# The global attention's slot in another order: two tiles' scores in a row, products with V behind the mask, then the output

**Trace summary.** How to read it: one execution, slowest core, us unless ns; L and a number is a source line. 1 busy time by engine, 2 the same in 40 slices (tenths; PEclk the granted TensorE clock), 3 DMA queues, 4 the chain that set the end, 5 groups by cost and what they waited for, 6 DMA issues and landing times.

```text
span 1547.8 us, 40438 instructions
## 1 busy us (share of the span) xinstructions
PE 1341.3 (87%) x15456; PEld 1025.9 (66%) x15520; DVE 1121.0 (72%) x2252; ACT 1056.1 (68%) x2301; POOL 1208.6 (78%) x1224
## 2 busy tenths in 40 slices
PE   3899999999999999867888888959779998889686
PEld 2576767666666666656777777747567776777565
DVE  2677777777777777757788788737468888788466
ACT  2687777777777777636667667739457777677487
POOL 2586979797979787977888788937578888888477
PEclk7999999999999999989999999979889999999798
DMA  6487787877777777814444544320024545553301
GB/s 173 86 150 140 138 138 137 137 137 137 137 138 137 137 139 136 154 29 69 102 78 77 79 78 73 80 53 14 1 49 80 75 77 74 82 84 74 63 15 55
DMA packets 502139, 147.57 MB, mean 95 GB/s; under 512 B 481554, under 2 KB 493372, under 8 KB 501948
## 3 DMA queue, kind: packets, MB, share of 16 engines
q1 hardware_dynamic: 498858, 144.20, 52.1%
q10 hardware_dynamic: 3090, 0.78, 0.2%
HBM read 8.40 MB, written 2.10 MB: 7 GB/s over the span
## 4 chain that ended last, share of the span: by engine, by line
POOL 24%; PE 15%; issue 6%; ACT 4%; DMA 4%; DVE 3%; SPq 1%; POOLq 0%; ACTq 0%; DVEq 0%
POOL lparts L568 6%; POOL work L586 5%; DMA lpt<-lparts 4%; POOL work L604 4%; POOL work L574 3%; PE bank L309 2%; PE quad L1563 2%; PE bank L311 2%; PE bank L310 2%; POOL big L643 1%; PE bank L1583 1%; PE bank L1611 1%; PE quad L309 1%; DVE mid L1031 1%; PE quad L310 1%
## 5 line engine op out<-in xcount | busy, mean ns | idle before, releaser
L476 POOL TENSOR_TENSOR parts<-prob,parts 128x1280 f16<-128x1280 f32 x128 | 336.6, 2630 | 94.7 <-ACT parts L707 79.3
L731 ACT ACTIVATE prob<-quad,negmax 128x128 f32<-128x128 f32 (+3 forms) x512 | 242.2, 533 | 58.6 <-DVE negmax L1037 48.7
L1037 DVE TENSOR_REDUCE negmax<-quad 128x2 f32<-128x256 f32 (+3 forms) x256 | 210.5, 822 | 95.3 <-PE quad L1447 94.0
L707 ACT ACTIVATE mid<-bank 128x512 fp32r<-128x512 f32 x192 | 115.3, 601 | 163.3 <-PE bank L311 86.8
L1563 PEld LDWEIGHTS quad<-big 64*128 64x128 f32 x3072 | 176.3, 188 | 27.1 <-issue 27.1
L1444 PE MATMUL quad<-mid 64*128 64x128 f32 (+3 forms) x1536 | 188.4, 350 | 1.1 <-ACT prob L731 0.9
L1563 PE MATMUL quad<-big 64*128 64x128 f32 x3072 | 185.3, 274 | 0.0
L568 POOL TENSOR_TENSOR lparts<-lprob,lparts 128x512 f16<-128x512 f32 x128 | 148.5, 1161 | 25.5 <-ACT lparts L707 25.5
L309 PEld LDWEIGHTS wide<-va_hi,pt 128*128 128x128 f16 x1280 | 116.9, 98 | 61.3 <-DMA pt<-parts 40.1
L1031 DVE TENSOR_TENSOR mid<-bank,mid 128x512 fp32r<-128x512 f32 x192 | 131.9, 687 | 33.1 <-ACT mid L707 30.7
L586 POOL TENSOR_TENSOR work<-work 128x1024 f32<-128x1024 f32 x64 | 152.8, 2388 | 0.2
(11 more groups left out here) (209 smaller groups left out, 3766.1 us busy)
## 6 DMA issues: line engine op xcount, KB each, us to landing
vsh<-lva SPq DMA_DIRECT2D x112, 130.0 KB, 2.4
pt<-parts SPq DMA_TRANSPOSE x128, 5.0
lpt<-lparts SPq DMA_TRANSPOSE x128, 3.1
out<-xf SPq DMA_DIRECT2D x8, 256.0 KB, 2.3
stage<-in_L_ffn_wqkv SPq DMA_DIRECT2D x2, 768.0 KB
hs<-xf SPq DMA_DIRECT2D x10, 127.0 KB
hs<-xf ACTq DMA_DIRECT2D x6, 127.0 KB
stage<-in_L_ffn_w SPq DMA_DIRECT2D x2, 341.0 KB
```

The lines of the kernel that those rows point to most:

```text
L476: pool.tensor_tensor(parts[g % 3][:, SCORES:], prob[g % 4][:, :], parts[g % 3][:, 0:SCORES], ALU.subtract).then_inc(p_lo, 1)
L731: ex = act.activation(prob[(2 * q + e) % 4][:, SO[j]:SO[j] + SW[j]], bank[2 * (n % 2) + e][:, 0:SW[j]], ACT.Exp, bias=negmax[:, q % 2, j, ...
L1037: dve.tensor_reduce(negmax[:, q % 2, j, :], two[:, :, 0:SW[j]], AX.X, ALU.max, negate=True).then_inc(s_max, 1)
```

**Old kernel.**

| | before |
|---|---|
| median of 3 runs | 1554.22 us (1553.38 to 1554.25) |
| the profiled execution's own time | 1549.64 us |
| its span in the profile | 1547.8 us |
| PE busy | 1341.3 us (87% of the span) |
| POOL busy | 1208.6 us (78%) |
| DVE busy | 1121.0 us (72%) |
| ACT busy | 1056.1 us (68%) |

**Reference program.**

```python
def _L0_attn_ref(x, w_q, w_k, w_v, w_o):
    q = jnp.einsum('ntc,hdc->nhtd', x, w_q)
    k = jnp.einsum('ntc,hdc->nhtd', x, w_k)
    v = jnp.einsum('ntc,hdc->nhtd', x, w_v)
    a = jnp.einsum('nhtd,nhsd->nhts', q, k) / jnp.sqrt(dk)
    a = jnp.where(mask, -jnp.inf, a)          # causal
    a = jax.nn.softmax(a, axis=-1)
    y = jnp.einsum('nhts,nhsd->nthd', a, v)
    return y.reshape(...) @ w_o

x = x + _layernorm(_L0_attn_ref(_layernorm(x), ...))
x = x + _layernorm(_L0_ffn_ref(_layernorm(x), ...))   # two layers, local attention and feed-forward
```

**Modification.** The instructions and their number stay; their order in the slot changes on four engines. On TensorE the scores of tiles 1 and 2 stand in a row, the first head's product with V stands directly behind the mask of tile 2 and ahead of the output product, the second head's directly behind the mask of tile 3, and the queries of a later pair come last. ScalarE cuts the first head's probabilities at the start of the slot and the second head's ahead of the exponentials of tile 1. VectorE norms the first head later, and takes the maxima of tile 0 ahead of the statistics. GpSimd copies the second head's last 512 columns first, and the next pair's first-head columns at the end of the slot.

```diff
--- before.py
+++ after.py
@@ -511,11 +511,9 @@
             first_norm(0, range(NT))
             for p in ASLOTS:
                 for q in pair_at(p, -1):
+                    a_high(2 * q + 1)
                     a_low(2 * q)
-                    a_high(2 * q + 1)
                     a_low(2 * q + 1)
-                for q in pair_at(p, 0):
-                    a_high(2 * q)
                 if p == -1:
                     first_root(1)
                     first_norm(1, range(NT))
@@ -539,6 +537,8 @@
                     add_back(b - 1)
                 if 0 <= b < BATCH - 2 and s == 7:
                     first_norm(b + 2, (2, 3))
+                for q in pair_at(p, 0):
+                    a_high(2 * q)
 
             def a_last_norm(step):
 
@@ -943,26 +943,27 @@
 
             a_turned(("x", 0))
             for p in ASLOTS:
+                for q in pair_at(p, -1):
+                    a_high(2 * q)
+                for q in pair_at(p, 1):
+                    a_qk(q, 0)
                 for use in turned_v(p):
                     a_turned(use)
-                for q in pair_at(p, 1):
-                    a_qk(q, 0)
                 for q in pair_at(p, -1):
-                    a_high(2 * q)
+                    a_high(2 * q + 1)
                 for use in turned_x(p):
                     a_turned(use)
                 for q in pair_at(p, 0):
                     a_exp(q, 1)
+                for use in turned_back(p):
+                    a_tail(use[1])
                 for q in pair_at(p, 1):
                     a_qk(q, 1)
-                for q in pair_at(p, -1):
-                    a_high(2 * q + 1)
+                for q in pair_at(p, 0):
+                    a_exp(q, 2)
                 for use in turned_y(p):
                     a_turned(use)
-                for use in turned_back(p):
-                    a_tail(use[1])
                 for q in pair_at(p, 0):
-                    a_exp(q, 2)
                     a_exp(q, 3)
                 for q in pair_at(p, 1):
                     a_exp(q, 0)
@@ -1303,24 +1304,20 @@
                     column_ahead(1)
                 for q in pair_at(p, 0):
                     a_max(q, 1)
-                for use in turned_v(p):
-                    a_turned(use)
                 for q in pair_at(p, 1):
                     a_qk(q, 0)
-                for q in pair_at(p, -2):
-                    a_norm(2 * q)
-                for use in turned_x(p):
+                for use in turned_v(p):
                     a_turned(use)
                 for q in pair_at(p, 0):
                     a_max(q, 2)
-                b, s = divmod(p, PAIRS)
+                for use in turned_x(p):
+                    a_turned(use)
+                for q in pair_at(p, -2):
+                    a_norm(2 * q)
                 if p == -1:
                     dve.wait_ge(s_x, 16)
                     n_at = a_stats(n_step, n_at, a_tile(x1, 1), stats0)
                     dve.wait_ge(xh_ready, NT)
-                    n_at = a_aggregate(n_step, n_at, stats0, mv0)
-                if s == 2 and 0 <= b < BATCH - 2:
-                    n_at = a_stats(n_step, n_at, a_tile(x1, b + 2), stats0)
                     n_at = a_aggregate(n_step, n_at, stats0, mv0)
                 for q in pair_at(p, 1):
                     a_qk(q, 1)
@@ -1328,22 +1325,25 @@
                     a_max(q, 3)
                 for use in turned_y(p):
                     a_turned(use)
+                for q in pair_at(p, 1):
+                    a_max(q, 0)
                 for use in turned_back(p):
                     a_turned(use)
+                for q in pair_at(p, -2):
+                    a_norm(2 * q + 1)
                 b, s = divmod(p, PAIRS)
                 if s == 4 and 1 <= b < BATCH:
                     if b >= 2:
                         dve.wait_ge(e_norm, 9 * b - 9)
                     e_at = a_stats(e_step, e_at, lambda j: bk[:, j, :], stats)
                     e_at = a_aggregate(e_step, e_at, stats, mv)
+                if s == 2 and 0 <= b < BATCH - 2:
+                    n_at = a_stats(n_step, n_at, a_tile(x1, b + 2), stats0)
+                    n_at = a_aggregate(n_step, n_at, stats0, mv0)
                 if s == 0 and 2 <= b <= BATCH:
                     dve.wait_ge(e_norm, 9 * b - 13)
                     e_at = a_stats(e_step, e_at, a_tile(x1, b - 2), stats)
                     e_at = a_aggregate(e_step, e_at, stats, mv)
-                for q in pair_at(p, 1):
-                    a_max(q, 0)
-                for q in pair_at(p, -2):
-                    a_norm(2 * q + 1)
                 if 0 <= p - WEIGHTS_AT < NT:
                     attention_table(0, 2 * (p - WEIGHTS_AT))
                     attention_table(0, 2 * (p - WEIGHTS_AT) + 1)
@@ -1708,30 +1708,29 @@
                     a_turned(use)
                 for q in pair_at(p, 0):
                     a_scores(q, 1)
+                    a_scores(q, 2)
+                for q in pair_at(p, -2):
+                    a_pv(2 * q)
                 for q in pair_at(p, -4):
                     a_out(q)
                 if p == PAIRS_A + 3:
                     b_qk(0, 0)
-                for q in pair_at(p, -2):
-                    a_pv(2 * q)
                 for use in turned_x(p):
                     a_turned(use)
-                for q in pair_at(p, 0):
-                    a_scores(q, 2)
                 for q in pair_at(p, 1):
                     a_qk(q, 1)
                 for use in turned_y(p):
                     a_turned(use)
                 for q in pair_at(p, 0):
                     a_scores(q, 3)
+                for q in pair_at(p, -2):
+                    a_pv(2 * q + 1)
+                for q in pair_at(p, 1):
+                    a_scores(q, 0)
                 for q in pair_at(p, 2):
                     a_qk(q, 0)
                 for use in turned_back(p):
                     a_turned(use)
-                for q in pair_at(p, -2):
-                    a_pv(2 * q + 1)
-                for q in pair_at(p, 1):
-                    a_scores(q, 0)
                 if p == PAIRS_A:
                     b_five(("x", 0))
             for l in range(DEPTH):
```

**Forecast.** The prediction took TensorE's list to bound the slot; 17 us of waits for transposes and 9 us of format switches come off, 26 us together: 1554 - 26 = 1528 us, range 1508 to 1547 us.

**After the run.** The kernel now needs 1.6% less time.

The kernel takes 1528.03 us (median of 4 runs, 1527.24 to 1528.84) where the kernel before takes 1553.8 us. The ratio is 0.9839, with a 95% interval of 0.9822 to 0.9856: 25.8 us less. The profiled execution took 1528.84 us, its span is 1527.0 us.

A forecast was written before the change was run, and what follows sets the result against it.

The forecast's parts named there:

- its two terms: Off TensorE's path in 64 slots: 17 us of waits for transposes and 9 us of format switches, together 26 us.
- TensorE's list bounds the slots: In the global attention, PE busy 151.79 of 160 us sets the slot's time; 64 full slots take about 575 us.
- The prediction's slot of 8.99 us: One slot, from the V projection's weights to the next slot's, 409.08 - 400.09 us; 64 make about 575 us.
- The wait of the products with V for their transposed probabilities: On TensorE, 0.27 us a slot was taken as gone through ScalarE's earlier cut: 64 x 0.27 = 17 us.
- Two returns from 16-bit to f32 products less in a slot: On TensorE, six returns a slot become four, two times 0.07 us, 0.14 us a slot, or 9 us.
- The way to the other side: Tile 3's scores find banks taken, 0.7 us a slot, about 1573 us; chance of slower by over 0.2%: 0.13.

**Why the prediction was right.**

The prediction said 1528 us, and 1528.03 us was measured. Its mechanisms hold: TensorE's list, the late transposes and the returns to f32. That the time agrees so closely is luck: its two terms, 26 us together, measured 19.0 us, and terms that it did not have made up the rest.

**TensorE's list bounds the slots.** The prediction took this from TensorE being busy for 151.79 of 160 us. That held in both kernels. The stretch from the first to the last full-width scores, 63 slots, went from 598.8 to 576.8 us, of which 553.0 us before and 545.0 us after are work, counted as the matmuls and the least distance between neighbouring blocks of them; the rest is waits, 45.8 us before and 31.7 us after. At the end of the changed stage 24.8 us are gained, of 25.8 us in the whole time; the first full-width scores come 45.6 - 42.0 = 3.6 us sooner, and the 63 slots give 22.0 us. The bound has little room around it: with the new lists on TensorE and VectorE alone TensorE's work fell by 7.0 us and the time not at all, as TensorE then waited for ScalarE. The prediction's slot of 8.99 us, read from one slot, is below the mean of 9.50 us; its sum does not use it.

**The wait of the products with V for their transposed probabilities, taken as gone, for 17 us.** The mechanism was right and the size too large: it went from 23.3 to 12.3 us, so 11.0 us. Two errors stand in the 17 us, and partly cancel. The wait was read as 0.27 us a slot from a view that counts from the estimated ends of matmuls, while by starts it was 23.3 / 63 = 0.37 us. And it was taken as gone because the transpose was thought to start earlier by more than the longest wait of 1.0 us, while just over half of it stays: 7.8 of the 12.3 us fall on the first head's product of two of the eight pairs in a sequence, the second and the last. Why these are left was not tried. That the second head's earlier cut (ScalarE's copy of the high parts, which GpSimd's subtraction needs) is part of the cause was shown by putting that cut alone back behind the copy of the keys: GpSimd's subtraction waited for it again, the products' wait went back up to 22.9 us, and the kernel took 1543.05 us, 15.0 us more than with the whole change. A rival, that the earlier cut matters by letting the exponentials go sooner, fell in that run, where the scores waited 4.4 us, against 3.7 us with the whole change. The first head's cut, ahead of which GpSimd had lost 68.2 of its 94.7 us before the change, was not moved by itself; and with TensorE's and VectorE's new lists alone, where the slots were stretched by another wait, the products waited only 6.9 us without any earlier cut, so the wait hangs on the length of the slot as well. From 300 to 500 us GpSimd's subtraction no longer waits for ScalarE's cut (20.1 us before), and GpSimd waits 15.6 us for the transposes to free its buffers instead.

**Two returns from 16-bit to f32 products less in a slot, for 9 us.** That held: the work fell by 8.0 us. With the output product and the later queries put back ahead of the products with V, which makes six returns again, the work rose by 9.2 us, the three matmuls of the V projection went from 0.46 to 0.55 us from first to third start, and the kernel took 1542.58 us, 14.6 us more, 11.0 us of it by the end of the changed stage. What it is in the product in front that makes the next three slow was not separated: behind four f32 transposes of 128 columns the three matmuls of the queries took 0.55 us as well. The Trainium skill, page "TensorE: Matmul & The Clock Gate", section "Back-to-back issue gap", gives 518 cycles at 2.4 GHz as the isolated gap of a matmul of 512 columns, which is 0.216 us; the traces' 0.23 us between f32 matmuls is near it, while 0.31 to 0.32 us behind a mask is not; the 0.131 us that the section gives for a sustained stream is not reached here.

**What the sum left out.** The queries and keys had waited 8.7 us for their PSUM bank and now wait 0.6 us. TensorE's own transposes and what stands behind them wait 5.7 us more in one place (the turning of results, behind the transposes of a next sequence's input) and 2.6 us less in another (the turning of a sequence's output), and the scores wait 1.8 us more. With the 11.0 and 8.0 us above these come to the 22.0 us of the slots within 0.2 us. The filling of the pipeline gave 3.6 us, of which 0.8 us are lost again by the end of the stage. In the filling TensorE makes the second pair's queries later than before; moving only those back cost nothing, so where the 3.6 us come from stays open.

**The way to the other side, exponentials too late for the scores.** The prediction named both cuts ahead of the exponentials of tile 1, and a wait of tile 3's scores. It did not come with all four lists: all scores together wait 3.7 us in the 63 slots, against 1.9 us before. Parts of the change bring such a wait, for other tiles and by other ways. With TensorE's and VectorE's new lists alone scores, mostly those of tile 0, waited 31.2 us for exponentials, and the kernel took 1555.39 us, no gain; with the second head's cut behind the exponentials of tile 2 they, mostly those of tile 2, waited 23.5 us, and it took 1561.55 us. With ScalarE's and GpSimd's new lists alone queries and keys waited 25.6 us, as VectorE took the copies in another order than ScalarE, and it took 1566.18 us.

So the main cause is: TensorE's list bounds this stage, and the change takes 8.0 us of work (two slow returns to f32 less in a slot) and 14.1 us of waits out of 63 slots, above all 11.0 us in which products with V waited for their transposes. Neither TensorE's and VectorE's new lists alone nor ScalarE's and GpSimd's alone gained anything.

**What to carry to other kernels.**

When one engine is full by its starts, count in its list the returns from 16-bit to f32 matmuls and the waits that end on it; both can be moved by order alone, and here they were 8 and 14 us of a stage of 600 us. Place work that feeds a long chain (cut, subtraction, transpose, product) in the time in which its engine would wait anyway. Move the lists of all engines that hand over the same buffers together: half of this reordering gained nothing, and the other half lost 13 us.

**What the runs showed of the hardware.**

Three f32 matmuls of 512 columns take longer when they follow a bf16 or f16 product, at a granted clock of 1.00: from the first to the third start of the V projection's matmuls it is 0.55 us behind a mask (61 slots before) and 0.46 us behind the queries (54 slots after). Not all of these 0.09 us is lost to the stage: two returns less in some 60 slots gave 8.0 us, and two more cost 9.2 us, so 0.07 to 0.08 us each. A 16-bit product is not needed for it. In the kernel after, the queries stand behind four f32 transposes in seven places, and take 0.55 us there too:

```profile
414.57 0.60 PE L1490 MATMUL wide<-ident,xh 128*128 128x128 f32 x4
414.92 0.48 PE L309 MATMUL bank<-xt_hi,big 128*128 128x512 f32 x1
415.24 0.39 PE L310 MATMUL bank<-xt_lo,big 128*128 128x512 f32 x1
415.47 0.40 PE L311 MATMUL bank<-xt_hi,big 128*128 128x512 f32 x1
```

The distance from f32 scores to their bf16 mask grows with the width, 0.20, 0.21, 0.26 and 0.32 us from the last scores' start for 128 to 512 keys, and the change leaves it. A busy share of 0.95 on PE hid all of it.

From issue to landing a transpose took 5.0 us (median) before and 5.4 us after. This does not follow the bytes moved: with ScalarE's and GpSimd's new lists alone it was 5.4 us at 136 GB/s from 360 to 520 us, before 5.0 us at 139 GB/s. In the four kernels in which the second head's subtraction never waits for its cut, so that GpSimd's two subtractions can follow each other closely, it is 5.2 to 5.6 us; in the four in which it does, 4.9 to 5.0 us.
